# Local convolutions with one matmul per channel, and band matrices written during the feed-forward part

### What does this kernel compute?

```python
local_long = causal_dwconv(v_in, fir_long.reshape(-1, fir_long.shape[-1])).reshape(B, L, H, dv)
local_short = causal_dwconv(v_in, fir_short.reshape(-1, fir_short.shape[-1])).reshape(B, L, H, dv)
...
def _L0_ffn_ref(x, w_gate, w_up, w_down):
    ...
    gate = fp4_linear(x, w_gate)
    y = fp4_linear(x, w_up)
    h = jax.nn.silu(gate) * y
    return fp4_linear(h, w_down)
x = L0_attn_hidden_states
xn = _layernorm(x, axis=-1)
x = x + _L0_attn_ref(xn, ...) + _L0_ffn_ref(xn, ...)
```

### What was edited?

The writing of the band matrices leaves the constants stage and is cut into 16 pieces, which SyncE issues in the feed-forward stage after the loads and stores of every fourth tile, from tile 4 to tile 64; SyncE's loop of that stage is written out instead of looped. In the convolution stage both filters of a channel become one 128x128 weight matrix and both halves one moving operand of 128 columns. Now the filters lie on the two halves of the partitions and the halves of a tile side by side in the bank; ScalarE's copy keeps its size, and the results go out in four DMAs of 64 partitions a round instead of two of 128.

```diff
+PIECES = 16
...
             sp.wait_ge(padded, 64)
-            for i in range(4):
-                sp.dma_start(d["bands"][:, 128 * i:128 * (i + 1), :].rearrange("p m c -> m p c"),
-                             fap(d["taps"], 128 * 192 * i + P - 1, [[192, 128], [-1, P], [1, 64]])).then_inc(bands_built, 16)
...
-            pipeline(sp, NT, [(0, load), (4, load_keep), (2, store_xnT)], unroll=4)
+            def build_bands(n, b):
+                i = n // 4 - 1
+                if n % 4 == 0 and 0 <= i < PIECES:
+                    m = 2 * D // PIECES
+                    sp.dma_start(d["bands"][:, m * i:m * (i + 1), :].rearrange("p m c -> m p c"),
+                                 fap(d["taps"], m * 192 * i + P - 1, [[192, m], [-1, P], [1, 64]])).then_inc(c["bands_built"], 16)
+
+            unrolled(NT, [(0, load), (4, load_keep), (2, store_xnT), (0, build_bands)])
...
                 for k in range(2):
-                    sp.dma_start(d["loc"][k, :, bass.ds(q, T), :], loc[:, b, k, :, :]).then_inc(loc_out[b], 16)
-
-            sp.wait_ge(c["bands_built"], 64)
+                    for w in range(2):
+                        sp.dma_start(d["loc"][k, 64 * w:64 * w + 64, bass.ds(q, T), :].rearrange("p t c -> p (t c)"),
+                                     loc[64 * k:64 * k + 64, b, w, :, :].rearrange("p t c -> p (t c)")).then_inc(loc_out[b], 16)
+
+            sp.wait_ge(c["bands_built"], 16 * PIECES)
             pipeline(sp, ROUNDS, [(0, load), (0, bands), (1, store)])
...
-                    to = loc[:, b, :, :, 4 * i:4 * i + 4].rearrange("p k t c -> p c k t")
-                    nc.scalar.copy(to, psum[i % 4][:, 0:8 * T].rearrange("p (c k t) -> p c k t", c=4, k=2)).then_inc(conv_taken, 1)
+                    to = loc[:, b, :, :, 4 * i:4 * i + 4].rearrange("p w t c -> p c w t")
+                    nc.scalar.copy(to, psum[i % 4][:, 0:8 * T].rearrange("p (c w t) -> p c w t", c=4, w=2)).then_inc(conv_taken, 1)
...
-                        for k in range(2):
-                            lhsT = band[:, batch, 2 * (chan % CB) + k, :]
-                            for w in range(2):
-                                at = (2 * ch + k) * T
-                                ins = nc.tensor.matmul(psum[i % 4][64 * w:64 * w + 64, at:at + T], lhsT,
-                                                       win[:, b, w, :, chan], start=True, stop=True)
+                        lhsT = band[:, batch, 2 * (chan % CB):2 * (chan % CB) + 2, :].rearrange("p k i -> p (k i)")
+                        at = 2 * ch * T
+                        ins = nc.tensor.matmul(psum[i % 4][:, at:at + 2 * T].rearrange("p (w t) -> p w t", w=2), lhsT, win[:, b, :, :, chan],
+                                               start=True, stop=True)
```

More of the change, by code:

```diff
@@ L1127, in store @@
                 for k in range(2):
-                    sp.dma_start(d["loc"][k, :, bass.ds(q, T), :], loc[:, b, k, :, :]).then_inc(loc_out[b], 16)
-            sp.wait_ge(c["bands_built"], 64)
+                    for w in range(2):
+                        sp.dma_start(d["loc"][k, 64 * w:64 * w + 64, bass.ds(q, T), :].rearrange("p t c -> p (t c)"),
+                                     loc[64 * k:64 * k + 64, b, w, :, :].rearrange("p t c -> p (t c)")).then_inc(loc_out[b], 16)
+            sp.wait_ge(c["bands_built"], 16 * PIECES)
             pipeline(sp, ROUNDS, [(0, load), (0, bands), (1, store)])
             for b in range(2):
-                sp.wait_ge(loc_out[b], 16 * ROUNDS)
+                sp.wait_ge(loc_out[b], 32 * ROUNDS)
         @block.gpsimd
@@ L1182, in take @@
                 if not isinstance(n, int) or n >= 2:
-                    act.wait_ge(loc_out[b], (n - b) * 16)
+                    act.wait_ge(loc_out[b], (n - b) * 32)
                 for i in range(2 * NBATCH):
                     act.wait_ge(conv_ready, 2 * NBATCH * n + i + 1)
-                    to = loc[:, b, :, :, 4 * i:4 * i + 4].rearrange("p k t c -> p c k t")
-                    nc.scalar.copy(to, psum[i % 4][:, 0:8 * T].rearrange("p (c k t) -> p c k t", c=4, k=2)).then_inc(conv_taken, 1)
+                    to = loc[:, b, :, :, 4 * i:4 * i + 4].rearrange("p w t c -> p c w t")
+                    nc.scalar.copy(to, psum[i % 4][:, 0:8 * T].rearrange("p (c w t) -> p c w t", c=4, w=2)).then_inc(conv_taken, 1)
             pipeline(act, ROUNDS, [(0, take)])
```

### What does the profiler show before the change?

One profiled execution on the slowest core, in us unless ns is written; L12 is line 12 of the kernel. 1 busy time (PEld: TensorE's weight loads), 2 busy tenths in 40 slices (PEclk: granted clock), 3 DMA queues, 4 the chain that ended last, 5 costly groups with the idle time before them and its releaser, 6 DMA issues. The chain is left out here.

```text
span 3646.7 us, 77520 instructions
## 1 busy us (share of the span) xinstructions
PE 3213.5 (88%) x23650; PEld 2276.5 (62%) x23650; DVE 2892.8 (79%) x8029; ACT 1870.5 (51%) x4338; POOL 1525.8 (42%) x2110
## 2 busy tenths in 40 slices
PE   1699999999999979999994698869999995999997
PEld 0366666666666645544442698857888883666665
DVE  3588888888888859988884799458986565999996
ACT  1344444444444448888884244312223235777775
POOL 0244544444455446666662000032322323555563
PEclk9999999999999999999997899978989996999998
DMA  9311111111111116677675999676667756667772
GB/s 206 83 56 56 56 56 58 58 58 58 56 56 55 57 45 184 167 181 181 167 187 136 244 299 288 234 150 152 166 154 178 171 123 200 198 210 219 220 220 80
DMA packets 795923, 521.78 MB, mean 143 GB/s; under 512 B 416392, under 2 KB 747296, under 8 KB 792608
## 3 DMA queue, kind: packets, MB, share of 16 engines
q1 hardware_dynamic: 781328, 487.76, 50.3%
q0 software_dynamic: 9600, 29.37, 2.4%
q10 hardware_dynamic: 4752, 1.50, 0.2%
HBM read 310.57 MB, written 224.66 MB: 147 GB/s over the span
## 5 line engine op out<-in xcount | busy, mean ns | idle before, releaser
L641 PE MATMUL banks<-wgu,f_xT 128*128 128x352 f32 x2048 | 642.0, 467 | 27.3 <-ACT f_xT L585 23.6
L641 PEld LDWEIGHTS banks<-wgu,f_xT 128*128 128x128 f32 x2048 | 379.9, 190 | 251.6 <-issue 59.2
L984 PE MATMUL banks<-p_xT,wqkv 128*128 128x512 f32 x768 | 370.1, 609 | 42.8 <-DVE p_y L812 29.9
L659 PE MATMUL banks<-wd,f_hT 128*128 128x256 f32 (+1 forms) x1536 | 377.5, 387 | 2.6 <-ACT f_hT L609 2.6
L1207 PE MATMUL banks<-l_win,l_band 128*64 128x64 f32 x4096 | 301.2, 335 | 77.8 <-DMA l_band<-bands_d 59.2
L1207 PEld LDWEIGHTS banks<-l_win,l_band 128*64 128x64 f32 x4096 | 299.4, 169 | 79.6 <-issue 79.6
L659 PEld LDWEIGHTS banks<-wd,f_hT 128*128 128x128 f32 (+1 forms) x1536 | 280.7, 189 | 98.7 <-issue 42.5
L614 ACT COPY f_dn<-banks 128x256 f32<-128x256 f32 x128 | 47.8, 374 | 511.2 <-PE banks L659 511.2
L810 DVE SCALAR_TENSOR_TENSOR p_y<-banks,taps,p_y 128x511 f32<-128x511 f32 x320 | 237.3, 741 | 57.6 <-ACT p_y L895 51.5
L1187 ACT COPY l_loc<-banks 128x512 f32<-128x512 f32 x128 | 133.1, 1040 | 246.9 <-PE banks L1207 246.9
L501 POOL TENSOR_TENSOR f_rs<-f_rs,nhalf 128x1 f32<-128x1 f32 x128 | 75.7, 592 | 429.7 <-DVE f_rs L535 429.7
(11 more groups left out here) (243 smaller groups left out, 7673.2 us busy)
## 6 DMA issues: line engine op xcount, KB each, us to landing
loc_d<-l_loc SPq DMA_DIRECT2D x16, 2048.0 KB, 13.2
s_qk<-qkT_d SPq DMA_DIRECT2D x64, 512.0 KB, 6.4
m_X<-loc_d SPq DMA_DIRECT2D x64, 512.0 KB, 6.3
bands_d<-taps_d SPq DMA_DIRECT2D x4, 4096.0 KB, 40.9
f_x<-in_hidden_states SPq DMA_DIRECT2D x128, 128.0 KB, 2.1
xnT_d<-f_xT SPq DMA_DIRECT2D x128, 128.0 KB, 1.9
f_keep<-in_hidden_states SPq DMA_DIRECT2D x128, 128.0 KB, 2.0
acc_d<-f_dn POOLq DMA_DIRECT2D x128, 128.0 KB, 2.1
```

The source lines that it names most:

```text
L641: ins = t.matmul(psum[2 + 2 * m + half][:, 0:GH], xT[:, b, 2 + k, :], c["wgu"][:, k, at:at + GH], start=k == 0, stop=k == 1)
L659: ins = t.matmul(psum[1][:, 0:D], hT[0:w, b, k, :], c["wd"][0:w, k, :], start=k == 0, stop=k == 5)
L984: ins = t.matmul(banks[:, p % 2, :], c["wqkv"][:, k, i // 2, (i % 2) * P:(i % 2 + 1) * P], xT[:, b, k, :], start=k == 0, stop=k == 1)
```

### What were the times without the change?

| | |
|---|---|
| time, median of 3 | 3654.36 us |
| profiled execution, time | 3648.2 us |
| profiled execution, span | 3646.7 us |
| TensorE matmul busy | 3213.5 us (88%) |
| VectorE busy | 2892.8 us (79%) |
| ScalarE busy | 1870.5 us (51%) |
| GpSimd busy | 1525.8 us (42%) |
| HBM read, written | 310.57 MB, 224.66 MB |
| convolution matmuls, first and last start | 2035.7, 2358.3 us |

### Faster or slower?

Faster: a run takes 0.58% less time than it did.

The kernel after the change takes 3632.89 us (median of 12 runs, 3606.64 to 3650.54), beside 3653.53 us before (median of 12 runs, 3638.30 to 3667.98). The ratio is 0.9942, with a 95% interval of 0.9916 to 0.9967: about 20 us faster, where 69 were forecast. The time lies outside the stated range of 3560 to 3608 us.

The account below looks back on a forecast made before the run. The prediction took SyncE's queue to bound the start and DMA the convolutions once TensorE leaves the path. Its terms, -47 us at the start, -25 in the convolutions, +3 for the pieces, gave -69 us: 3585 us, range 3560 to 3608.

Parts of the forecast that it names:

- the same bytes stay: Convolution stage: DMA engines at a share of 1.00 move unchanged bytes, so little behind TensorE is free.
- The start: Constants stage: without the band matrices' writing it ends with its compute, at about 67.5 us, saving 47 us.
- The pieces in the feed-forward part: Feed-forward part: 16 pieces of 3.8, perhaps 5 us mostly hide behind loads issued a tile ahead; 3 us allowed.
- The feared 147 us: Rival, feed-forward part: each of 16 pieces loses a whole 9.2 us tile, giving 3729 us; slower by over 0.2%: 0.03.
- The DMA bound: Convolution stage: TensorE leaves the path, but DMA engines at a share of 1.00 leave little free; 25 us gained.
- the place of the gain: Last 80 us of the convolutions: DMA share 0.64 leaves 29 us idle, of which 25 us are taken.
- The matmul term: Convolutions: 1024 matmuls at the 128x128 transposes' 0.137 us each, so 140 us of TensorE instead of 301.2.
- The sum: Whole kernel: -47 (start) - 25 (convolutions) + 3 (pieces) = -69 us, giving 3585 us.

### Why was the prediction wrong?

**The main cause.** The prediction was 3585 us and the kernel took 3632.9. The change stores the convolution results in four DMAs a round from 64 partitions each (lower half twice, then upper half twice) instead of two from all 128, and such a DMA reads SBUF, the memory on the chip, at about half the rate: the last 4 MB of results, alone on the DMA engines, left at 183 GB/s instead of 341. The convolution stage is bound by its DMAs (their engines' busy share was 0.95 over the stage), so this lengthened it from 366.4 to 394.4 us and used up most of what the change had won elsewhere. It is shown from both sides. With 64-partition stores alone put into the kernel before, there with the halves taking turns, the time rose by 36 us (ratio 1.009, interval 1.0058 to 1.0121) and the stage to 395.1 us. With full-width stores of the same bytes in the changed kernel, the stage fell to 347.0 us and the time to 3580.5 us (ratio 0.9831, interval 0.9802 to 0.986). Four full-width DMAs of 1 MB instead of two of 2 MB gave 3583.2 us, so the cut into more and smaller DMAs is not the cause. Much of the price hung on the order: with only the order of the four stores changed, so that the halves took turns, 10.2 of the 47.4 us between 347.0 and 394.4 were left. The Trainium skill, "SBUF — State Buffer", section "Door 1: The DMA port swizzle", says that partitions 0 to 63 reach only half of the 16 ports that a DMA uses, with 196 GB/s for 64 partitions and 328 GB/s for 128 at 1 MiB. The rates in the traces agree, 183 and 341 GB/s; ports they do not show.

**The step that failed.** The prediction said of the convolution stage that "the same bytes stay" and took the DMA time as unchanged: the stores' new form got no term in its sum, though the change cuts them into four DMAs of 64 partitions a round. Bytes were the same; the rate was not, and the term put at nothing measured 394.4 - 347.0 = 47.4 us of the stage.

**The start was right.** The prediction took 47 us off the constants stage, because the queue of SyncE wrote the band matrices while all engines were through. The feed-forward part started 44.6 us earlier. With the band matrices' move alone the kernel was 41 us faster (3601.3 beside 3642.2 us). The 2.4 us between 47 and 44.6 are the constants' compute, whose last piece started at 69.22 instead of 66.52 us.

**The pieces in the feed-forward part were right.** The prediction allowed 3 us for 16 pieces in a queue that also loads the tiles. They cost 1.4 us, which single traces do not tell from nothing: a load behind a piece took 5.4 us to issue instead of 0.4, but it is issued a tile (about 9 us) ahead. The feared 147 us, a tile lost for each piece, did not appear.

**The DMA bound was right, the place of the gain only in part.** The prediction held that TensorE leaves the path and that DMA allows 25 us more, all of it from idle DMA engines in the last 80 us. With full-width stores the new matmuls shortened the stage by 366.4 - 347.0 = 19.4 us. Half of that, 9.7 us, was there when the last window load had been issued, and 9.8 us came behind it. Cutting TensorE's busy time by a further 91 us, with other operands, brought 6.5 us. Because DMA bounds the stage, slower stores cost time though they run beside matmuls. The last 4 MB, from their issue to the scan's first load, took 10.4 us longer than with full-width stores, and the other 37.0 us of the 47.4 fell in the rounds before. Eight rounds at that 10.4 us would be 83 us (an estimate), so the half rate was paid in part and not in full.

**The matmul term was wrong in size.** The prediction priced a matmul with 128x128 weights and 128 columns at 0.137 us, the mean of the transposes in the same trace (a sixth of them narrower), 140 us in all. It took 0.222 us, 227 us in all, in every round alike. Its moving columns lie 256 bytes apart; with neighbouring columns it took 0.133 us. The transposes were of nearly the right shape but not of the right spacing. The old convolution matmuls had the spacing and 64-wide weights, and they took 0.0735 us for 64 columns, which would be 0.147 us for 128. So neither row alone had the price. Off the path, this cost little.

**The sum.** In the traces the change moved the stage's start by -43.2 us and its length by +28.0 us, together -15.2 us, inside the interval of the measured ratio (-31 to -12 us). With full-width stores it is -43 - 19 = -62 us, and that kernel measured -62 us. That they meet so closely is partly luck: the interval of that ratio spans 51 to 72 us.

**What stays open.** Letting the two halves of the partitions take turns in the four stores shortened the stage from 394.4 to 357.2 us (ratio 0.9869, interval 0.9833 to 0.9906), although the last 4 MB still went at 195 GB/s. The Trainium skill, "DMA: Bandwidth & Descriptors", section "Rules for kernel authors", says of two transfers to disjoint halves "Don't bother — they serialize". The last 4 MB agree; the rest of the stage, 36 us shorter, does not, and the measurement decides. With the old matmuls, stores that took turns still cost 28.7 us, and where the DMA engines were near idle at their issue, only 210 to 214 GB/s moved in the next 12 us. Which of the neighbours in the queue a store overlaps was not measured. A second thing open is the window loads: in both kernels they too go to 64 partitions at a time, 4 MB a round, and no run changed them. The part of the kernel behind the convolutions took 1273 to 1297 us in the traces with no order that follows the changes, so small differences in the time of single traces are not read as effects.

### What carries over to other kernels?

Before taking a DMA's time as unchanged, compare more than its bytes: the number of partitions it spans counts too, and so can the order in the queue. A matmul that packs two results on the two halves of the partitions can turn a full-width store into two half-width ones, and in a stage bound by DMA that can cost more than the matmuls win. If a stage shows a DMA share near 1.00, price every DMA that the change touches first and the compute engines last.

Before taking a matmul's price from another row, compare the spacing of the moving columns and the width of the weights together: here one row matched in shape, another in spacing, and both gave a price at least a third too low. And a change of two halves is worth timing in its halves: here one half alone was better than both.

### What did the runs show of the hardware that was not expected?

- A share of busy DMA engines of 0.81 to 0.86 went with 341 GB/s in one trace and with 183 GB/s in the other: the share says that packets are under way, not how fast they go.
- The same four 64-partition stores, with the halves taking turns instead of lower, lower, upper, upper, made the stage 37 us shorter, though alone they ran at 195 GB/s against 183.
- A fp32 matmul of 128x128 weights and 128 columns cost 0.222 us with columns 256 bytes apart and 0.133 us with neighbouring ones. With 128x64 weights and 64 columns 256 bytes apart it cost 0.0735 us, a third and not a half.
